# The output bias and half of the causal masks of the maxima go from TensorE to VectorE

## The chip, the core and the metric

The kernel runs on one core of one Trainium2 chip. The metric is the device time of one execution in microseconds; what is compared is the median of several executions. Of each kernel one execution is also profiled: it gives the span from the first to the last instruction, the busy time of every engine, and for each instruction when it ran and what it waited for.

## The reference

The input x has 4 sequences of 1024 rows of 256 numbers. Two residual blocks follow one another, both with layer norms in front and behind:

```
x = x + layernorm(attention(layernorm(x)) )      # 16 heads of 16, causal softmax, then  out @ Wo.T + bo
x = x + layernorm(ffn(layernorm(x)))             # silu(x W1.T) * (x W3.T), Walsh-Hadamard over 1024, then W2.T
```

Everything is float32. The attention scores are `q k / 4`, with minus infinity where the key comes after the query, and the bias `bo` is a vector of 256 numbers that is added to every row of the attention's output.

## The kernel before

**Groups and bodies.** Attention is worked off in 16 head groups t of four heads (NT = 16; four groups for each sequence). The program is an unrolled sequence of bodies, t = -1 to 20 (`each_body`). In body t the four engines work on several things at once, interleaved by a fixed plan of twelve steps s with two places each: the scores, the exponentials and the products with V of group t; the row maxima of group t+1; the front (layer norm, Q, K, V) of a later tile of 256 rows; the output projection ("attn") of tile t-4; and the feed-forward network of tile t-5 (eight "ffn" units and two "down" units). `plan_of(t)` gives the plan: EARLY plans up to body 3, FULL for bodies 4 to 10, LATE for 11 to 15, TAIL for 16 to 20. All four engines issue in that order, and they wait for one another by semaphores alone. Below, bodies 5 to 10 are called full bodies and 11 to 14 late bodies; body 4 has the FULL plan but no feed-forward network yet, and body 15 has no maxima.

**The maxima.** A causal softmax needs the maximum of each row first. For group t+1 the score matrix is formed in 24 pieces k = 0 to 23 (`piece`): a query block i of 128 rows, a key range that begins at 0 or 512, and a width w of 128 to 512 keys, for one pair p of the group's heads. For each piece TensorE does two matmuls side by side in different row halves of the array (`max_piece`, line 694), for two heads; VectorE reduces the two results, 128 x 2w numbers, to their negated maxima (`reduce_piece`, line 1045). Sixteen of the 24 pieces end on the diagonal. There `mask_piece` (line 704) adds minus 1e30 above the diagonal: for each of the two heads a bf16 matmul of an identity with a mask block of 128 x 128, accumulated onto the last 128 columns. A later pair of scores (line 717) is exponentiated by ScalarE (line 878) and multiplied with V (line 735).

**The banks.** All results but the products with V go through a ring of seven PSUM banks, laid out when the program is written (`ring_of_banks`): before TensorE writes, it waits until the last reader of those banks is done (`wait_for_banks`). So a reduction that ends late holds TensorE at the unit that is next to use its banks.

**The output projection.** For each tile and each half of its rows TensorE does six matmuls of 128 x 256 (line 602: values split in a high and a low part) and two more with a matrix of ones and a tile whose first row is the bias (line 657). When both halves are done, ScalarE copies the 128 x 512 result from PSUM to the tile `an` (line 838). VectorE takes the statistics of `an`, GpSimd the inverse deviation, ScalarE normalises it, and GpSimd adds it to the residual.

**Places that matter below.** In the FULL plan the pieces k = 4, 8, 10, 12 and 14 of the maxima are followed on TensorE by full-array matmuls: ffn unit 3, ffn unit 5, attn, ffn unit 6 and ffn unit 7; k = 19 by down unit 1; k = 0 by ffn unit 0 and k = 18 by the next scores. In the LATE plan k = 4 is followed by scores, k = 8 by ffn unit 4, k = 10 by attn, 12 and 14 by ffn units 6 and 7, and k = 19 by a product with V.

Of the kernel before, what the change touches and what calls it, by code (L numbers as in the profile page):

```python
# [20 lines left out]
F32 = mybir.dt.float32  # L21
# [6 lines left out]
P = 128  # L28
# [158 lines left out]


def second_of_four(t, k):
    return narrow_piece(t, k) and piece(t, k)[0] == 1  # L190
# [40 lines left out]
def block(nc, x, wqT, wkT, wvT, woT, bo, w1T, w3T, w2T, had, ident, upper, out):  # L231
    ctx = ExitStack()
    with ctx:
# [23 lines left out]
        wo = [sb(f"wo_{n}", [P, KC, D], F32R) for n in ("hi", "lo")]  # L257
        bo_r = [sb(f"bo_{n}", [P, D], F32R) for n in ("hi", "lo")]
        ones = sb("ones", [P, P], F32R)
        w13 = [sb(f"w13_{n}", [P, 2, KC, H], F32R) for n in ("hi", "lo")]  # L260
# [37 lines left out]

        hadF, upF, bo_row = On[:, 0, 0:P], On[:, 0, P:2 * P], On[0:1, 1, 0:D]
        raw_wo = raw[:, 1536:2048].rearrange("p (k n) -> p k n", k=KC)  # L300
# [74 lines left out]
        vg_set = sem("vg_set")  # L375
        m_full, m_red = sem("m_full"), sem("m_red")

# [33 lines left out]
        def _(sp):  # L411
# [150 lines left out]
            for dst, src in ((hadF, had), (upF, upper), (raw_wo, woT.rearrange("(k p) n -> p k n", p=P)),  # L562
                             (bo_row, bo.rearrange("(o n) -> o n", o=1))):
                sp.dma_start(dst, src).then_inc(rest_in, 16)
# [31 lines left out]
        def _(pe):  # L596
# [22 lines left out]
            def x_part(kind, j, i, n):  # L619
# [31 lines left out]
                elif kind == "attn":  # L651
                    if i == 0:
                        pe.wait_ge(c_ohi, c + 1)
                        pe.wait_ge(c_olo, c + 1)
                    split_products(half, oT, wo, slice(i * P, (i + 1) * P), slice(0, D), KC, stop=False)
                    for n in range(2):
                        mm = nc.tensor.matmul(half, ones[:], bo_r[n][:], start=False, stop=(n == 1))
                    done = c_attn
# [27 lines left out]
            def max_piece(t, par, k):  # L686
                p, i, r, k0, w, diag = piece(t, k)
                for part in NEEDS[maxima_shared(t)][k]:
                    pe.wait_ge(stacked[par][part][p], 32 * (t // 2 + 1))
                if not second_of_four(t, k):  # L690
                    wait_for_banks("max", k, t)
                for half in range(2):
                    lo = 64 * half
                    mm = nc.tensor.matmul(max_banks(k, t)[:, half, :], Qs[par][lo:lo + 48, p, i * P:(i + 1) * P],  # L694
                                          Ks[par][lo:lo + 48, p, k0:k0 + w], start=True, stop=not diag)
                    if not diag:
                        mm.then_inc(m_full, 1)

            def mask_piece(t, k):

                _, _, _, _, w, diag = piece(t, k)
                if diag:
                    for half in range(2):
                        nc.tensor.matmul(max_banks(k, t)[:, half, w - P:w], identB[:], maskB[:],  # L704
                                         start=False, stop=True).then_inc(m_full, 1)
# [84 lines left out]
            def bodies(t, *rest):  # L790
                if t == 4:
                    pe.wait_ge(w2_set, 1)
                    pe.wait_ge(lo_set, 5)
                    pe.wait_ge(w13_set, 3)
# [10 lines left out]
        def _(act):  # L805
# [3 lines left out]
            def x_reader(kind, j, n, reused=True):  # L809
# [22 lines left out]
                elif kind == "maxT":  # L832
                    act.wait_ge(m_T, after(m_T, 2 * u + j + 1))
                    act.wait_ge(mrow_in[j], after(mrow_in[j], 64 * u))
                    copy(mrow[:, j, :], whole[0:32, 0:P]).then_inc(m_row, 1)
                elif kind == "attn":
                    act.wait_ge(c_attn, after(c_attn, c + 1))
                    act.wait_ge(c_x1, after(c_x1, c))
                    copy(an, halves).then_inc(c_raw, 1)
                elif kind == "ln2T":  # L840
# [45 lines left out]
            def late_weights():  # L886
                act.wait_ge(rest_in, 64)
                act.wait_ge(small_set, 1)
                copy(bo_r[0][0:1, :], bo_row).then_inc(hi_set, 1)
                copy(wo[0][:], raw_wo).then_inc(hi_set, 1)  # L890
# [63 lines left out]
        def _(dve):  # L954
# [56 lines left out]
            def x_reader(kind, j, n):  # L1011
# [6 lines left out]
                elif kind == "qk":  # L1018
                    dve.wait_ge(a_qkhi, after(a_qkhi, 2 * a + j + 1))
                    hi, lo = front_qk(a, j)  # L1020
                    minus_hi(lo, halves, hi).then_inc(a_qklo, 1)
                elif kind == "ln2T":
                    dve.wait_ge(c_hi, c + 1)
# [12 lines left out]
            def reduce_piece(t, k):  # L1036
                p, i, r, k0, w, diag = piece(t, k)
                dve.wait_ge(m_full, 2 * NM * t + 2 * k + 2)
                dst = m0[:, :, i] if r == 0 else m1[:, :, i - 4]
                if narrow_piece(t, k):  # L1040
# [19 lines left out]
            def split(n):  # L1060
                dst, src, hi = ((wqk[1][:, :, 0:D], raw_q, wqk[0][:, :, 0:D]), (wqk[1][:, :, D:2 * D], raw_k, wqk[0][:, :, D:2 * D]),
                                (wv[1][:], raw_v, wv[0][:]), (bo_r[1][0:1, :], bo_row, bo_r[0][0:1, :]),
                                (wo[1][:], raw_wo, wo[0][:]))[n]
# [3 lines left out]
            def body(t, par, second, maxima, front, wo_stage, ffn_stage):  # L1067
# [4 lines left out]
                for s in range(NS):  # L1072
                    if (t, s) == (-1, 4):
                        split(3)
                        split(4)
                    m = (2 * s, 2 * s + 1) if maxima else ()
# [49 lines left out]
            nc.vector.memset(mhalf[:], -0.5)  # L1126
            nc.vector.memset(ones[:].bitcast(F32), 1.0)
            for n in range(2):
                nc.vector.memset(bo_r[n][:].bitcast(F32), 0.0)
            nc.vector.memset(spare[:], 0.0).then_inc(small_set, 1)  # L1130
# [158 lines left out]
```

## Time and profile before

| | |
|---|---|
| median of 3 executions (lowest, highest) | 932.66 us (931.1, 934.44) |
| the profiled execution | 931.87 us |
| its span, first to last instruction | 929.9 us |
| TensorE matmuls busy | 868.5 us, 93% of the span, 6928 instructions |
| VectorE busy | 641.6 us, 69%, 1306 instructions |
| ScalarE busy | 524.1 us, 56%, 909 instructions |
| GpSimd busy | 317.9 us, 34%, 533 instructions |

The span is what the instructions cover; the execution's own time has 2 us more around it. Busy time is the sum of the instructions' own durations. The matmuls of TensorE overlap one another, so its share says that it seldom stands still, and not that it could do no more.

### The profile page before, as it was taken

The page shows a single profiled execution, that of the slowest core. Times are in us where ns is not written, and L with a number is a line of the kernel's source. Part 1 is how long each engine was busy: PE and PEld are TensorE (multiplying, and loading weights), DVE is VectorE, ACT ScalarE, POOL GpSimd, SP SyncE. Part 2 cuts the span into 40 slices and gives each one's busy share as a digit, 9 for nine tenths or more (in the row PEclk, how much of TensorE's full clock was granted, in tenths as well). Part 3 has the DMA queues.
Part 4 walks back from the last instruction along what each step waited for, and adds up shares of the span by engine and source line. Part 5 has one row for each costly group of instructions (what it writes and reads, how often), then busy time and mean ns, then how long its engine had stood idle before and what let it go on. Part 6 is the DMA issues. An engine that isn't in the chain of part 4 may idle for free.

```text
span 929.9 us, 18845 instructions
## 1 busy us (share of the span) xinstructions
PE 868.5 (93%) x6928; PEld 587.5 (63%) x6928; DVE 641.6 (69%) x1306; ACT 524.1 (56%) x909; POOL 317.9 (34%) x533
## 2 busy tenths in 40 slices
PE   4988899899999999999999999999999999998996
PEld 4745445344476676667666676657565656688996
DVE  6767876868876777767677776776777684366553
ACT  3334665665656565656557565656566575744443
POOL 1217422322332323234242323333333434344444
PEclk9988999999999999999999999999999999999998
DMA  4656264243423232322324232122121212121100
GB/s 144 206 174 230 63 217 142 76 135 101 131 79 121 82 126 82 110 77 63 121 86 133 71 109 85 56 67 73 55 75 55 86 55 70 44 64 48 47 13 23
DMA packets 79308, 88.20 MB, mean 95 GB/s; under 512 B 12785, under 2 KB 61554, under 8 KB 79218
## 3 DMA queue, kind: packets, MB, share of 16 engines
q1 hardware_dynamic: 79218, 87.00, 29.7%
q8 instruction: 56, 0.92, 0.4%
q14 instruction: 34, 0.28, 0.1%
HBM read 48.43 MB, written 38.01 MB: 93 GB/s over the span
## 4 chain that ended last, share of the span: by engine, by line
PE 66%; DVE 13%; ACT 10%; issue 5%; POOL 3%; DMA 2%; SPq 1%; POOLq 0%; DVEq 0%; ACTq 0%
PE Rp L602 23%; PE Vp L735 12%; PE Rp L717 10%; PE Rp L679 8%; PE Rp L694 8%; DVE m L1045 6%; ACT Pt L878 6%; PE Rp L704 4%; ACT work L863 1%; DVE st L961 1%; POOL hh_lo L1188 1%; DVE work L1033 1%; DVE hw L1030 1%; POOL rs L1160 1%; DVE work L973 1%
## 5 line engine op out<-in xcount | busy, mean ns | idle before, releaser
L1045 DVE TENSOR_REDUCE m<-Rp 128x2 f32<-128x1024 f32 (+3 forms) x344 | 338.8, 1000 | 89.7 <-PE Rp L694 59.9
L878 ACT ACTIVATE Pt<-Rp 128x1024 f32<-128x1024 f32 (+2 forms) x352 | 292.0, 838 | 99.8 <-PE Rp L717 94.8
L717 PE MATMUL Rp<-Qs,Ks 50*128 50x512 f32 (+3 forms) x768 | 167.0, 439 | 6.2 <-DVE m L1045 3.2
L735 PE MATMUL Vp<-Pt,Vg 128*32 128x512 f32 (+3 forms) x1536 | 167.6, 501 | 3.0 <-POOL Pt L1176 2.5
L694 PE MATMUL Rp<-Ks,Qs 48*128 48x512 f32 (+3 forms) x768 | 146.4, 377 | 22.5 <-DVE m L1045 9.7
L717 PEld LDWEIGHTS Rp<-Qs,Ks 50*128 50x128 f32 x768 | 71.2, 185 | 146.0 <-issue 83.1
L1188 POOL TENSOR_TENSOR hh_lo<-work,hh_hi 128x256 fp32r<-128x256 f32 x128 | 93.3, 738 | 87.2 <-ACT hh_hi L807 87.0
L1030 DVE SCALAR_TENSOR_TENSOR hw<-work,Rp 128x256 f32<-128x256 f32 x128 | 53.7, 420 | 90.7 <-ACT work L848 79.6
L1173 POOL TENSOR_TENSOR spare_p<-spare_p 1x1 f32<-1x1 f32 x128 | 23.7, 185 | 258.3 <-ACT Pt L878 233.7
L602 PE MATMUL Rp<-nT_hi,w_hi 128*128 128x256 f32 x512 | 108.8, 294 | 0.0
L694 PEld LDWEIGHTS Rp<-Ks,Qs 48*128 48x128 f32 x768 | 75.1, 188 | 49.7 <-ACT Pt L878 22.3
L602 PE MATMUL Rp<-nT_lo,w_hi 128*128 128x256 f32 x512 | 101.2, 279 | 0.0
L602 PE MATMUL Rp<-nT_hi,w_lo 128*128 128x256 f32 x512 | 100.6, 278 | 0.0
L1160 POOL TENSOR_TENSOR rs<-ve,mhalf 128x2 f32<-128x2 f32 x64 | 44.5, 695 | 157.7 <-DVE ve L969 157.6
L848 ACT ACTIVATE work<-Rp 128x256 f32<-128x256 f32 x128 | 48.4, 378 | 69.0 <-PE Rp L602 69.0
L1176 POOL TENSOR_SCALAR_AFFINE_SELECT Pt<-Pt 128x512 f32<-128x512 f32 x128 | 80.4, 628 | 0.0
L602 PEld LDWEIGHTS Rp<-nT_hi,w_hi 128*128 128x128 f32 x512 | 77.7, 190 | 1.8 <-issue 1.2
L679 PE MATMUL Rp<-w_hi,hh_hi 128*128 128x256 f32 x256 | 74.7, 292 | 3.9 <-POOL hh_lo L1188 3.9
L602 PEld LDWEIGHTS Rp<-nT_hi,w_lo 128*128 128x128 f32 x512 | 78.0, 188 | 0.0
L602 PEld LDWEIGHTS Rp<-nT_lo,w_hi 128*128 128x128 f32 x512 | 77.9, 188 | 0.0
L807 ACT ACTIVATE work<-Rp 128x256 f32<-128x256 f32 (+2 forms) x50 | 23.9, 477 | 88.3 <-PE Rp L679 71.1
L704 PE MATMUL Rp<-maskB,identB 128*128 128x128 bf16 x512 | 73.6, 226 | 0.0
(117 smaller groups left out, 1296.9 us busy)
## 6 DMA issues: line engine op xcount, KB each, us to landing
Qs<-qk_scratch SPq DMA_DIRECT2D x136, 96.0 KB, 2.2
Ks<-qk_scratch SPq DMA_DIRECT2D x136, 96.0 KB, 2.2
o_scratch<-On SPq DMA_DIRECT2D x32, 256.0 KB, 2.4
qk_scratch<-qk_hi SPq DMA_DIRECT2D x28, 256.0 KB, 3.2
qk_scratch<-qk_hi SPq DMA_DIRECT2D x12, 512.0 KB, 2.8
qk_scratch<-qk_lo SPq DMA_DIRECT2D x24, 256.0 KB, 3.2
work<-in_x SPq DMA_DIRECT2D x21, 256.0 KB, 2.9
work<-o_scratch SPq DMA_DIRECT2D x32, 128.0 KB
```

The lines of the kernel that those rows point to most:

```text
L602: mm = nc.tensor.matmul(dst, left[lh][:, k, lcols], right[rh][:, k, rcols], start=(n == 0), stop=stop and n == 3 * k_chunks - 1)
L679: mm = nc.tensor.matmul(half, hh[lh][:, k, j * P:(j + 1) * P], w2[rh][:, k, :], start=(k == 0 and m == 0), stop=(k == NF - 1 and m == 2))
L694: mm = nc.tensor.matmul(max_banks(k, t)[:, half, :], Qs[par][lo:lo + 48, p, i * P:(i + 1) * P], Ks[par][lo:lo + 48, p, k0:k0 + w], start=T ...
L704: nc.tensor.matmul(max_banks(k, t)[:, half, w - P:w], identB[:], maskB[:], start=False, stop=True).then_inc(m_full, 1)
L717: mm = nc.tensor.matmul(pair("score", 2 * s + p, t)[:, half, at:at + n], Ks[par][lo:lo + 50, pp, kb * P:(kb + 1) * P], Qs[par][lo:lo + 50, ...
L735: mm = nc.tensor.matmul(Vp[32 * h:32 * h + 32, CH - n:CH], Vg[par][:, kb, h, :], Pt[:, s % 2, h, 0:n], start=(kb == 0), stop=(kb == 4 * c ...
L878: nc.scalar.activation(Pt[:, s % 2, 2 * p:2 * p + 2, 0:n], pair("score", 2 * s + p, t)[:, :, 0:n], ACT.Exp, scale=SCALE).then_inc(exp_done, 1)
L1030: nc.vector.scalar_tensor_tensor(hw[:, j % 2, :], th[:, j % 2, :], 1.0, whole[:, 0:QT], ALU.add, ALU.mult)\
L1045: nc.vector.tensor_reduce(dst[:, 2 * p:2 * p + 2], pair("max", k, t)[:, :, 0:w], AX.X, ALU.max, negate=True)\
L1160: nc.gpsimd.tensor_tensor(rs[:, n, :], ve[:, n, :], mhalf[:], ALU.pow).then_inc(s_rs, 1)
L1176: nc.gpsimd.affine_select(out=v, in_=v, compare_op=ALU.is_ge, fill=0.0, base=0, pattern=[[0, HG], [1, P]], channel_multiplier=-1).then_inc ...
L1188: nc.gpsimd.tensor_tensor(hh[1][:, j, :], hf[:, j % 2, :], hh[0][:, j, :].bitcast(F32), ALU.subtract)\
```

## The change

The bias: it is no longer multiplied on TensorE. A tile `bias` of 128 x 256 is filled once by a DMA that repeats the vector over all partitions; the tiles `ones` and `bo_r`, their memsets, the split of the bias in two parts (one small copy on ScalarE, one subtraction on VectorE) and the two matmuls for each half tile go. VectorE, in place of ScalarE, takes the result of the projection out of PSUM, and adds the bias as it does.

The masks: for groups t from 5 to 15, eight of the sixteen diagonal pieces are masked by VectorE (`vector_masks`): those of width 128 (k = 0, 4, 8, 14) and the last two query blocks of both pairs (k = 10, 12, 18, 19). VectorE adds the mask block to the last 128 columns of both heads, in place in PSUM, signals itself, waits for that signal, and then reduces as before. The two mask matmuls of these pieces go. The other eight pieces, and all of the groups up to 4, are masked as before. In the diff the first edit of the kind "attn" is ScalarE's, the second VectorE's.

```diff
+def vector_masks(t, k):
+
+    return t >= 5 and piece(t, k)[5] and (piece(t, k)[1] >= 6 or piece(t, k)[4] == P)
+
+
+def masked_ahead(t, k):
+
+    return sum(vector_masks(u, j) for u in range(t + 1) for j in range(NM if u < t else k + 1))
...
-        bo_r = [sb(f"bo_{n}", [P, D], F32R) for n in ("hi", "lo")]
-        ones = sb("ones", [P, P], F32R)
+        bias = sb("bias", [P, D])
...
-                             (bo_row, bo.rearrange("(o n) -> o n", o=1))):
+                             (bias[:], bo.rearrange("(o n) -> o n", o=1).to_broadcast([P, D]))):
...
-                    split_products(half, oT, wo, slice(i * P, (i + 1) * P), slice(0, D), KC, stop=False)
-                    for n in range(2):
-                        mm = nc.tensor.matmul(half, ones[:], bo_r[n][:], start=False, stop=(n == 1))
+                    mm = split_products(half, oT, wo, slice(i * P, (i + 1) * P), slice(0, D), KC)
...
-                if diag:
+                if diag and not vector_masks(t, k):
                     for half in range(2):
                         nc.tensor.matmul(max_banks(k, t)[:, half, w - P:w], identB[:], maskB[:],
...
-                elif kind == "attn":
-                    act.wait_ge(c_attn, after(c_attn, c + 1))
-                    act.wait_ge(c_x1, after(c_x1, c))
-                    copy(an, halves).then_inc(c_raw, 1)
+                elif kind == "attn":
+                    dve.wait_ge(c_attn, after(c_attn, c + 1))
+                    dve.wait_ge(c_x1, after(c_x1, c))
+                    nc.vector.tensor_tensor(an, halves, bias[:].rearrange("p (o d) -> p o d", o=1).to_broadcast([P, 2, D]), ALU.add)\
+                      .then_inc(c_raw, 1)
...
                 dve.wait_ge(m_full, 2 * NM * t + 2 * k + 2)
+                if vector_masks(t, k):
+                    block = max_banks(k, t)[:, :, w - P:w]
+                    nc.vector.tensor_tensor(block, block, maskB[:].rearrange("p (o q) -> p o q", o=1).to_broadcast([P, 2, P]), ALU.add)\
+                      .then_inc(m_msk, 1)
+                    dve.wait_ge(m_msk, masked_ahead(t, k))
...
-            nc.vector.memset(ones[:].bitcast(F32), 1.0)
-            for n in range(2):
-                nc.vector.memset(bo_r[n][:].bitcast(F32), 0.0)
```

In VectorE's order the new add stands where attn's reader stands: in the FULL and LATE plans between the reductions of k = 10 and k = 11, in the TAIL plan ahead of the shift of the last layer norm and of the statistics of `an`.

## Rows read from the trace of the kernel before

**Rows 1.** The page's second part: TensorE's granted clock, tenths, 40 slices.

```profile
PEclk9988999999999999999999999999999999999998
```

**Rows 2.** Windows of a full and a late body: length, busy us (instructions) by engine, clock, DMA.

```profile
371.30:424.80 53.50, 52.62 (x436) 35.89 (x437) 38.58 (x83) 32.13 (x57) 17.72 (x31) 1.00 0.30 96
639.00:693.00 54.00, 52.29 (x433) 33.56 (x432) 38.64 (x76) 31.54 (x58) 18.54 (x34) 1.00 0.22 64
```

**Rows 3.** Chain of waits, full body: start, us, what; k=8 mask, bias, exp before k=19.

```profile
381.82 0.22 PE Rp L704 x2
...
387.68 0.24 PE Rp L657 x2
...
404.35 0.82 ACT Pt L878
```

**Rows 4.** TensorE's timeline, masked piece of 512 (k=7), from its scores: start, duration.

```profile
378.45 0.33 PE L717 MATMUL Rp<-Qs,Ks 50*128 50x128 f32 x2
...
379.41 0.28 PE L602 MATMUL Rp<-xT_lo,wqk_hi 128*128 128x256 f32 x1
```

**Rows 5.** TensorE's timeline, the same with a piece of 512 without mask (k=22).

```profile
412.89 0.33 PE L717 MATMUL Rp<-Qs,Ks 50*128 50x128 f32 x2
...
413.77 0.40 PE L602 MATMUL Rp<-wv_lo,xT_hi 128*128 128x256 f32 x2
```

**Rows 6.** TensorE's timeline: pieces ahead of products with V, masked (k=7), unmasked (k=13).

```profile
690.96 0.45 PE L694 MATMUL Rp<-Ks,Qs 48*128 48x512 f32 x2
...
691.55 0.62 PE L735 MATMUL Vp<-Pt,Vg 128*32 128x256 f32 x5
...
393.40 0.40 PE L694 MATMUL Rp<-Ks,Qs 48*128 48x512 f32 x2
393.73 0.64 PE L735 MATMUL Vp<-Pt,Vg 128*32 128x512 f32 x4
```

**Rows 7.** VectorE's timeline, full body, after the reduction of k=8.

```profile
383.93 0.42 DVE L1030 SCALAR_TENSOR_TENSOR hw<-work,Rp 128x256 f32<-128x256 f32 x1 [0.82 <-ACT work L848]
384.38 0.42 DVE L1033 TENSOR_TENSOR work<-hw,Rp 128x256 f32<-128x256 f32 x1
384.72 0.68 DVE L1045 TENSOR_REDUCE m<-Rp 128x2 f32<-128x512 f32 x1
```

**Rows 8.** Groups by line and shape: busy us, mean ns; VectorE's 128x512 from PSUM.

```profile
L956 DVE TENSOR_TENSOR qk_lo<-Rp,qk_hi 128x512 fp32r<-128x512 f32 x28 | 19.3, 689 | 22.9 <-ACT qk_hi L807 22.9
```

**Rows 9.** VectorE's timeline, full body: the reduction of k=11.

```profile
389.60 1.23 DVE L1045 TENSOR_REDUCE m<-Rp 128x2 f32<-128x1024 f32 x1 [1.64 <-PE Rp L694]
```

**Rows 10.** VectorE's timeline, late body: before and at the reduction of k=8.

```profile
692.90 1.29 DVE L1005 TENSOR_TENSOR work<-work,oT_hi 128x512 f32<-128x512 f32 x1
694.12 0.41 DVE L1045 TENSOR_REDUCE m<-Rp 128x2 f32<-128x256 f32 x1
```

**Rows 11.** TensorE's timeline, late body: first matmul of ffn unit 5; scores 12.

```profile
694.92 0.48 PE L602 MATMUL Rp<-nT_hi,w_hi 128*128 128x256 f32 x2
...
701.67 0.50 PE L717 MATMUL Rp<-Qs,Ks 50*128 50x512 f32 x2
```

**Rows 12.** ScalarE's timeline, late body: the copy of attn and the exponential behind it.

```profile
699.71 0.60 ACT L807 ACTIVATE work<-Rp 128x512 f32<-128x512 f32 x1 [0.82 <-PE Rp L657]
...
700.51 1.01 ACT L878 ACTIVATE Pt<-Rp 128x1024 f32<-128x1024 f32 x1
```

**Rows 13.** Chain of waits in a late body and in body 4: start, us, what.

```profile
712.24 1.14 DVE m L1045
...
246.41 1.14 DVE m L1045
```

**Rows 14.** ScalarE's timeline at a full body's start.

```profile
417.20 1.08 ACT L863 ACTIVATE work<-work,nmr,rs 128x256 f32<-128x256 f32 x2
```

**Rows 15.** VectorE's timeline in the tail: the shift ahead of attn's statistics.

```profile
844.07 0.16 DVE L991 SCALAR_TENSOR_TENSOR nmr<-mv,rs 128x2 f32<-128x2 f32 x1 [0.81 <-POOL rs L1160]
```

**Rows 16.** ScalarE's timeline at the program's start: the split of V's weights.

```profile
10.63 0.63 ACT L807 ACTIVATE wv_hi<-Pt 128x512 fp32r<-128x512 f32 x1 [0.69 <-DMA Pt<-in_wvT]
```

More of the change, by code:

```diff
@@ L297, in block @@
         raw_q, raw_k, raw_v = (raw[:, i * 512:(i + 1) * 512].rearrange("p (k n) -> p k n", k=KC) for i in range(3))
-        hadF, upF, bo_row = On[:, 0, 0:P], On[:, 0, P:2 * P], On[0:1, 1, 0:D]
+        hadF, upF = On[:, 0, 0:P], On[:, 0, P:2 * P]
         raw_wo = raw[:, 1536:2048].rearrange("p (k n) -> p k n", k=KC)
@@ L375, in block @@
         vg_set = sem("vg_set")
-        m_full, m_red = sem("m_full"), sem("m_red")
+        m_full, m_msk, m_red = sem("m_full"), sem("m_msk"), sem("m_red")
         m_all, m_hi, m_cat, m_T, m_row = (sem(n) for n in ("m_all", "m_hi", "m_cat", "m_T", "m_row"))
@@ L694, in max_piece @@
                     mm = nc.tensor.matmul(max_banks(k, t)[:, half, :], Qs[par][lo:lo + 48, p, i * P:(i + 1) * P],
-                                          Ks[par][lo:lo + 48, p, k0:k0 + w], start=True, stop=not diag)
-                    if not diag:
+                                          Ks[par][lo:lo + 48, p, k0:k0 + w], start=True, stop=not diag or vector_masks(t, k))
+                    if not diag or vector_masks(t, k):
                         mm.then_inc(m_full, 1)
@@ L792, in bodies @@
                     pe.wait_ge(w2_set, 1)
-                    pe.wait_ge(lo_set, 5)
+                    pe.wait_ge(lo_set, 4)
                     pe.wait_ge(w13_set, 3)
@@ L888, in late_weights @@
                 act.wait_ge(small_set, 1)
-                copy(bo_r[0][0:1, :], bo_row).then_inc(hi_set, 1)
                 copy(wo[0][:], raw_wo).then_inc(hi_set, 1)
@@ L1061, in split @@
                 dst, src, hi = ((wqk[1][:, :, 0:D], raw_q, wqk[0][:, :, 0:D]), (wqk[1][:, :, D:2 * D], raw_k, wqk[0][:, :, D:2 * D]),
-                                (wv[1][:], raw_v, wv[0][:]), (bo_r[1][0:1, :], bo_row, bo_r[0][0:1, :]),
+                                (wv[1][:], raw_v, wv[0][:]),
                                 (wo[1][:], raw_wo, wo[0][:]))[n]
@@ L1074, in body @@
                         split(3)
-                        split(4)
                     m = (2 * s, 2 * s + 1) if maxima else ()
```

## The prediction

> **What bounds the kernel now.** I first read the clock line of the page: TensorE has its upper level, 2.4 GHz, nearly everywhere; the slices at 8 and 9 are at the start and at the end [rows 1]. So durations of the middle can be added up. Then the windows, one body each: a full body takes 53.5 us, of which TensorE's matmuls cover 52.6 and VectorE's work 38.6; a late body is alike, 54.0 with 52.3 and 38.6 [rows 2]. VectorE has 15 us a body to spare, TensorE one. Then the chain of waits through a full body: nearly all of its steps are matmuls that follow one another, and the mask pairs (0.22 us each) and the bias pairs (0.24) stand in it [rows 3]. Its exceptions say where TensorE's time is not what counts: the scores' exponential ahead of k=19 (0.82 us), during which TensorE waits, so what it does meanwhile, the mask of k=18, is free [rows 3]; and the body's start, where ScalarE works off the normalisation of y and two exponentials in a row [rows 14], so the mask of k=0 is free as well. In late bodies and in body 4 the chain runs for some us through VectorE instead, up to a reduction that TensorE's next scores wait for [rows 13].
>
> **What a mask pair is worth on TensorE.** The chain's 0.22 us is cut from modelled ends of matmuls that overlap, so I measure by starts. From the first matmul of the scores to the third full-array matmul behind the piece: with the mask 379.41 - 378.45 = 0.96 us [rows 4], without it 413.77 - 412.89 = 0.88 us [rows 5]; the shapes are the same. A mask pair ahead of a full-array matmul thus costs 0.08 us. I read this so: the weights of the next full-array matmul have to be loaded in any case, and behind the mask pair that load is hidden. Ahead of a product with V, whose weights are narrow, the pair costs its whole length: the V product starts 691.55 - 690.96 = 0.59 us behind the masked piece, and 393.73 - 393.40 = 0.33 us behind an unmasked one, which makes 0.26 us [rows 6]. The widths of 128 and 384 have no unmasked counterpart in the trace: I take 0.07 for them, between 0.03 and the chain's 0.22. The Trainium skill, "TensorE: Matmul & The Clock Gate", section on the back-to-back issue gap, gives a stream of weight load and matmul pairs about 81 ns each at 128 columns; by that a mask pair would be an estimated 0.16 us everywhere, twice what rows 4 and 5 show, and a full body would gain some 0.5 us more than I count below.
>
> **What a bias pair is worth.** Two matmuls in the middle of twelve full-array ones of the same length: 0.24 us in the chain [rows 3], and nothing hides behind them. Four per tile: 0.48 us, of which I take 0.47.
>
> **What VectorE pays.** A mask is an addition over 128 x 256 numbers, from PSUM and back into PSUM, and then a wait for itself. No row shows VectorE writing to PSUM. The nearest: an operation of this length that reads PSUM, 0.42 us, whose follower waits for it and starts 384.38 - 383.93 = 0.45 us after it; without such a wait the next starts 384.72 - 384.38 = 0.34 us later [rows 7]. I take 0.46; the lower bound is 0.34, the upper bound the 0.69 of twice the length [rows 8]. The Trainium skill, "VectorE: DVE Perf Modes", section on the drain, says that a semaphore between two VectorE operations costs nothing; rows 7 show 0.11 us. By the skill the mask would cost 0.34 and a late body would save the 0.11 us that it loses at k=8 below. The bias add is 128 x 512 from PSUM, like the 0.69 us of rows 8, and starts its follower 0.6 us later.
>
> **Full bodies (5 to 10).** On the path are the masks of k = 4, 8, 10, 12, 14 and 19, all ahead of full-array matmuls: 6 x 0.07 = 0.42, and the bias 0.47: 0.89 us. VectorE's additions are hidden if its idle times hold them. Behind k=8 it waits 0.82 us for ScalarE's tanh [rows 7]: 0.46 fits. Between k=10 and k=11 it waits 1.64 us [rows 9]; now the mask of k=10 (0.46) and the bias add (0.6) lie there, and attn ends 0.6 sooner, which leaves about 0.0: the reduction of k=11 starts as soon as its piece is ready, as before. That place is the tightest, and at 0.69 a mask it would lose about 0.15 us. Behind the pair k = 18 and 19, 2 x 0.46 later, TensorE has 3 us of down unit ahead of the next user of those banks. Six bodies: 6 x 0.89 = 5.3 us.
>
> **Late bodies (11 to 14).** At k=8 VectorE comes late in any case: a multiplication of 1.29 us lies ahead of the reduction, which runs from 694.12 to 694.53 [rows 10]; ffn unit 5 needs that bank at 694.92 [rows 11]. With the mask the reduction ends at 694.12 + 0.46 + 0.41 = 694.99, and unit 5 starts at about 695.03: 0.11 us lost, and the gain of k=8 with it. Then mask and bias save 0.07 + 0.47, so 0.43 is left. ScalarE gives something back here: its copy of attn (0.60 us, from 699.71) pushes the exponential to 700.51 [rows 12], and scores 12 wait for that until 701.67 [rows 11]; without the copy the exponential can start 0.8 us sooner and the scores' own wait of about 0.2 goes. Then k=12 0.07 and k=19, ahead of a product with V, 0.26. k=14 and 18 lie in the stretch where VectorE and ScalarE set the pace [rows 13]: nothing. 0.43 + 0.2 + 0.07 + 0.26 = 0.96 us; four bodies 3.8 us. At 0.69 a mask it would be 0.6, at 0.34 it would be 1.1.
>
> **The rest.** Body 4: the bias saves 0.47 up to the stretch in which VectorE sets the pace [rows 13], and the masks of k = 18 and 19 (2 x 0.46) come right behind that stretch and take it back: 0, between -0.5 and +0.5. Body 15: bias 0.47. Body 16, the first of the tail: 0.47. Bodies 17 to 19: the statistics of `an` stand behind a shift that waits 0.81 us for GpSimd [rows 15], so neither the earlier end of attn nor the add shows: 0, at most 3 x 0.47 = 1.4. The start: the memsets that go (0.7 us on VectorE) stand ahead of work that ScalarE takes up only when V's weights have landed, at 10.63 [rows 16]: 0; if that cover were gone, 0.7. The bias DMA is now 128 KB in place of 1 KB, the last load in SP's first batch, and no one needs it before body -1: 0. The statistics, GpSimd's steps and the next tile's DMAs move along with attn.
>
> **Sum.** 5.3 + 3.8 + 0 + 0.5 + 0.5 = 10.1 us from the profiled execution's 931.87: 921.8. That execution is 0.8 us below the median, so the median would be about 922.5 us, 1.1% faster.
>
> **Rivals.** First, the masks are worth the chain's 0.22 us everywhere: a full body gains 6 x 0.22 + 0.47 = 1.79, a late one about 1.2 (k=8 stays bound by VectorE), together 10.7 + 4.8 + 1.0 = 16.5, median 916. For it speaks the chain and rows 6, against it rows 4 and 5. Second, writing into PSUM makes the mask dearer, 0.69 us or more: 6 x 0.74 + 4 x 0.6 + 1.0 - 0.5 = 7.3, median 925; at 1.0 us a mask the late bodies gain nothing and body 4 loses one: about 4 gained, 928.5. For it speaks that no row shows such a write, against it that all reads of PSUM at this length agree on 0.42. Third, no change beyond 0.3%: the places that I call free of VectorE's delays, above all k=10 with the bias add, turn into waits of 0.7 us a body; 10 x 0.7 = 7 of the 10.1 us are gone, median 930. Against it are the idle times of rows 7 and 9. Fourth, slower: TensorE, with less to do, is granted its lower level, 1.2 GHz, at times, as in the lower slices of the page, which lie where it had stood idle [rows 1]. A slice (929.9 / 40 = 23.2 us) at 9 tenths lacks 2.3 us of clock. If each full and late body lost as much, 23 us less the 10 gained would make it 945; from six such bodies on it is over 0.3% slower. Against it: a late body has matmuls in 52.3 of its 54.0 us and keeps 1.00 [rows 2], and loses 1 us of both.
>
> **Chances and range.** A measurement of this kernel tells about 0.3%, 2.8 us, from no change. The forecast (918.5 to 926.5) 0.52, the full price of the masks 0.15, a dear VectorE write with a gain of 3 to 6 us 0.13, no change 0.12, slower 0.08. Faster: 0.52 + 0.15 + 0.13 = 0.80. Eight in ten lie between 914.5, which holds the full price, and 929.5, which holds the dear write.
>
> **What the profile after would show.** Matmuls of line 704's kind 512 - 176 = 336, bias matmuls none; a new VectorE group of 88 additions with a mean between 0.35 and 0.5 us, and one of 16 at 0.69. A full body at 52.6 us, a late one 1 us shorter than before; in late bodies ffn unit 5 waiting for the reduction of k=8. The step on the masks is wrong if full bodies fall by 1.5 us or more; the one on VectorE if the additions take over 0.6 us or the chain of a full body goes through reductions that it does not go through now; the whole if the clock line has new lower slices between its ends.

## The result, and the profile after

The changed kernel took 929.13 us (median of 9; 923.5 to 931.67), the kernel before 934.13 us on the same occasion (median of 9; 931.1 to 937.1): ratio 0.9941, 95% interval 0.9919 to 0.9962: faster by 5.5 us by the ratio, by 5.0 by the medians. The sign is as forecast, the size about half of the 10.1 us. On two later occasions the same kernel had ratios of 0.9914 (0.989 to 0.9938) and 0.992 (0.9895 to 0.9946). The profiled execution took 923.5 us with a span of 921.4, 8.5 us below that of before. Three single executions of later runs (1028.96, 1502.5 and 4207.17 us) are left out of all numbers below.

The page of the changed kernel, busy time by engine and the granted clock (answers to [rows 1]):

```profile
PE 850.6 (92%) x6688; PEld 572.7 (62%) x6688; DVE 701.0 (76%) x1406; ACT 516.0 (56%) x892; POOL 318.9 (35%) x533
...
PEclk9978999999999999999999999999999999999999
```

Its groups by line and shape, VectorE's additions, and TensorE's masks that are left:

```profile
L1048 DVE TENSOR_TENSOR Rp<-Rp,maskB 128x256 f32<-128x256 f32 x88 | 37.4, 425 | 7.0 <-PE Rp L701 6.7
...
L1027 DVE TENSOR_TENSOR work<-Rp,bias 128x512 f32<-128x512 f32 x16 | 11.1, 691 | 2.9 <-PE Rp L611 2.9
```

```profile
L711 PE MATMUL Rp<-maskB,identB 128*128 128x128 bf16 x336 | 48.6, 227 | 0.0
```

Writing into PSUM costs VectorE nothing extra: 0.425 us, like the reads of the same length in [rows 7]. The windows of two full bodies and a late one, here cut at the bodies' own starts, and last the same late body (13) in the kernel before (answers to [rows 2]):

```profile
362.40:415.00 52.60, 51.30 (x416) 34.81 (x412) 43.89 (x92) 31.60 (x56) 17.68 (x31) 1.00 0.31 97
415.00:468.30 53.30, 51.77 (x416) 35.09 (x413) 43.96 (x92) 31.60 (x56) 17.70 (x31) 1.00 0.31 96
...
671.70:720.50 48.80, 46.72 (x376) 30.29 (x372) 40.89 (x81) 29.30 (x52) 17.07 (x30) 1.00 0.23 67
```

```profile
677.10:727.00 49.90, 48.19 (x399) 31.41 (x394) 35.78 (x72) 29.74 (x53) 17.00 (x30) 1.00 0.22 66
```

The prediction took 54.0 us for a late body, but the window of [rows 2] is cut across two; a late body of the kernel before is 49.9 us long, and the changed one is 1.0 us shorter, not 5. VectorE works 5 us more in each body; body 7 takes 52.6 us, the forecast's length, and body 8, with the same work, 53.3. For all bodies I take the start of the first scores in each trace (from body 16 on the start of attn, and for the last row that of the last ffn unit 0) and compare body lengths with the first profile of before. Microseconds gained, by stretch:

| stretch | forecast | change, three profiles | bias alone | masks alone | no additions | chosen, two profiles |
|---|---|---|---|---|---|---|
| up to body 4's start | 0 | 0.3, -0.9, -0.3 | 0.1 | -1.9 | -1.1 | -1.1, -0.6 |
| body 4 | 0 | -0.8, -0.8, -0.8 | 0.5 | -2.7 | 0.6 | -0.9, -0.9 |
| bodies 5 to 10 | 5.3 | 3.9, 4.2, 3.8 | 2.3 | 1.6 | 5.2 | 4.6, 4.6 |
| bodies 11 to 14 | 3.8 | 3.8, 3.6, 4.2 | 2.7 | 1.4 | 5.1 | 3.9, 3.8 |
| body 15 | 0.5 | 0.4, 0.4, 0.3 | 0.4 | -0.2 | 0.4 | -0.6, -0.4 |
| body 16 | 0.5 | 2.0, 2.3, 2.1 | 0.9 | 1.3 | 2.2 | 1.8, 2.2 |
| bodies 17 to 19 | 0 | -1.5, -1.3, -1.0 | -1.1 | -0.4 | -1.3 | -0.5, 0.0 |
| rest | 0 | 0.4, 0.4, 0.0 | 0.5 | 0.4 | 0.4 | 0.5, 0.4 |
| span | 10.1 | 8.5, 7.8, 8.3 | 6.4 | -0.5 | 11.4 | 7.8, 9.0 |

A second profile of the kernel before agrees with its first within 0.15 us in each of bodies 4 to 10 and 0.6 in every stretch. Some entries hold TensorE's lower level, 1.2 GHz, which one execution has and another has not: -1.5 in body 3 (masks alone, both of the chosen version; it stands in the row up to body 4's start) and about -1.4 in body 4 of the same three. The first bodies also vary by 1 us either way; the second of the change and the one without additions, at -0.9 and -1.1, have another 3.4 us at the lower level, at 42 us. The rest repeats.

### The profile page after: what moved, and what is told of

Same layout as the page of the kernel before. It is cut to its first block, busy times and chain, and to the rows that moved or that the text cites. A ratio compares the mean times of both kernels' runs of the same rounds, so it can differ in the third digit from the quotient of the medians.

```text
span 921.4 us, 18448 instructions
## 1 busy us (share of the span) xinstructions
PE 850.6 (92%) x6688; PEld 572.7 (62%) x6688; DVE 701.0 (76%) x1406; ACT 516.0 (56%) x892; POOL 318.9 (35%) x533
## 4 chain that ended last, share of the span: by engine, by line
PE 65%; DVE 15%; ACT 9%; issue 6%; POOL 3%; DMA 1%; SPq 1%; POOLq 0%; DVEq 0%; ACTq 0%
PE Rp L611 22%; PE Vp L742 12%; PE Rp L724 10%; PE Rp L686 8%; PE Rp L701 8%; DVE m L1057 6%; ACT Pt L881 6%; PE Rp L711 3%; DVE st L963 2%; ACT work L866 2%; POOL hh_lo L1196 1%; DVE hw L1037 1%; DVE work L1040 1%; DVE work L975 1%; POOL rs L1168 1%
## 5 line engine op out<-in xcount | busy, mean ns | idle before, releaser
L611 PEld LDWEIGHTS Rp<-nT_hi,w_hi 128*128 128x128 f32 x512 | 77.3, 188 | 11.4 <-issue 8.5
L686 PE MATMUL Rp<-w_lo,hh_hi 128*128 128x256 f32 x256 | 71.3, 278 | 0.0
L686 PE MATMUL Rp<-w_hi,hh_lo 128*128 128x256 f32 x256 | 71.2, 278 | 0.0
```

Source lines behind the costliest of these rows:

```text
L611: mm = nc.tensor.matmul(dst, left[lh][:, k, lcols], right[rh][:, k, rcols], start=(n == 0), stop=stop and n == 3 * k_chunks - 1)
L686: mm = nc.tensor.matmul(half, hh[lh][:, k, j * P:(j + 1) * P], w2[rh][:, k, :], start=(k == 0 and m == 0), stop=(k == NF - 1 and m == 2))
```

## The experiments

**Both kernels again.** No edit: e1_before is the kernel before, e2_after and e10_after are the changed one.

> The kernel before, unchanged, timed against itself so that the granted clock of each of its executions is seen. Theory A (the change takes 6 to 7 us out of the program, and TensorE's lower level comes and goes in both kernels alike): ratio 1.000 within 0.003, and clocks from execution to execution spread as those of the changed kernel, 0.971 to 0.987. Rival (less work on TensorE brings more time at its lower level, which eats part of the gain): all clocks here at 0.983 to 0.987, no execution above 936 us.

> The changed kernel once more, with a second profile. Theory A: ratio about 0.993 (0.991 to 0.996), the profile's bodies 5 to 14 as in the first one: full bodies 0.3 to 0.9 us shorter than before, late bodies 1.0 us shorter; the medians of both kernels' clocks within 0.002 of one another. Rival (lower level more often): its median clock 0.005 or more below that of the kernel before; its fastest executions 8 us under the fastest of before, its median only 4 to 5.

> The changed kernel a third time, for its clocks. So far 6 of its 15 executions had a clock under 0.980, and 4 of 36 of the kernel before on the same two occasions whose clocks are known. If the change itself brings the lower level: again about 4 in 10 under 0.980, and a ratio of 0.993 to 0.995. If it was chance: about 1 in 10, ratio 0.991 to 0.992. In both cases executions at 0.984 to 0.987 take 923 to 926 us.

Measured: e1_before 932.94 us, ratio 1.000 (0.9984 to 1.0015); e2_after 924.81 us, e10_after 924.81 us, ratios as above. Of 68 executions of the kernel before whose clocks are listed 6 had a mean clock under 0.980 (on the second occasion 3 of 34, where the expectation has 4 of 36); of the changed kernel 5 of 9 on the first occasion, then 1 of 6 and 0 of 6. At 0.984 or above the medians are 932.4 us (44 executions) and 924.3 us (12): 8.0 us apart. Under 0.980 they are 935.5 (6) and 930.7 us (6). So the first occasion's small gain goes with its lower clocks (those of the kernel before were not listed then), and it did not come again; 0 of 6 on the last occasion is what its expectation called chance. All 21 executions together have a median of 925.86 us, before 932.99 (68).

**The bias alone and the masks alone.** In the first, VectorE masks nothing:

```diff
-    return t >= 5 and piece(t, k)[5] and (piece(t, k)[1] >= 6 or piece(t, k)[4] == P)
+    return False
```

> The bias part alone, all masks on TensorE. Theory A: 0.46 us in each of bodies 5 to 14, 0.2 more in each of the four late ones, 0.5 in each of bodies 4, 15 and 16, and a loss of 0.5 in each of bodies 17 to 19: 4.6 + 0.8 + 1.5 - 1.5 = 5.4 us, ratio 0.994; full bodies all shorter by the same 0.4 to 0.5, without the pattern of 0.3 and 0.9. Rival (the additions on VectorE, of which this one is the longest, make body 4 and the tail lose): body 4 loses 0.8 here too, 4 us in all, ratio 0.996. If the tail's loss came from the masks (it can not, by A: the tail has none), it would be gone here.

Measured: 926.51 us, ratio 0.9927 (0.9909 to 0.9944). The full bodies gain 0.33 to 0.44 each, without a pattern, body 4 0.5, the late ones 0.69 on the mean, and bodies 17 to 19 lose 1.1 though there are no masks. Theory A held, with 0.39 on the mean of the full bodies for its 0.46. The second is the kernel before with the change's mask edits only:

```diff
+                if vector_masks(t, k):
+                    block = max_banks(k, t)[:, :, w - P:w]
...
+                      .then_inc(m_msk, 1)
+                    dve.wait_ge(m_msk, masked_ahead(t, k))
```

> The masks alone, the bias as before on TensorE and ScalarE. Theory A: 0.3 us in each full body, 0.3 in each late one, body 4 loses 1.3, tail unchanged: 1.8 + 1.2 - 1.3 = 1.7 us, ratio 0.998. The loss of 0.36 us ahead of the scores' maxima k=13 in bodies 6 and 8 needs both parts and is gone. Rival (masks worth the chain's 0.22 us each): 6 x 1.3 + 4 x 0.6 = 10 us, ratio 0.989. Rival (masks worth nothing, everything gained comes from the bias): ratio 1.000 or above.

Measured: 931.03 us, ratio 0.9973 (0.9957 to 0.9988), as theory A had it in sum; both rivals fell. Body 4 loses 1.3 besides its 1.4 of clock, as expected. But bodies 6 and 8 gain -0.04 and -0.08 here and 5, 7, 9 and 10 0.37 to 0.46: the loss does not need the bias, the masks alone make it. There my expectation was wrong.

**No additions.** Neither engine masks those 88 pieces:

```diff
-                if vector_masks(t, k):
-                    block = max_banks(k, t)[:, :, w - P:w]
...
-                    dve.wait_ge(m_msk, masked_ahead(t, k))
```

> The changed kernel without VectorE's 88 mask additions: these pieces are masked by neither engine, which leaves that part of the computation out. Theory A (what the additions cost lies in body 4, in bodies 6 and 8, and at k=8 of the late bodies): body 4 gains about 0.5 us over before, bodies 6 and 8 0.8, late bodies 1.1 to 1.3, the other full bodies 0.8 to 0.9 as with the change: 1.3 + 1.0 + 0.8 = 3 us less than the change. Rival (the additions cost everywhere, and a mask pair is worth 0.22 us on TensorE): full bodies gain 1.3 us or more, 8 us less than the change.

Measured: 920.59 us, ratio 0.9876 (0.9849 to 0.9902). The full bodies gain 5.2 us, the forecast's 5.3; each 0.78 to 0.98. So TensorE's side had been priced right in sum, near 0.07 a mask and not the chain's 0.22, and the additions take 1.2 us from full bodies, 1.2 from late ones (5.1 less 3.9) and 1.4 from body 4. In bodies 6 and 8 most of what comes back lies at one place. TensorE's timeline of body 8 in the changed kernel, scores 13 and the maxima k=13 (in brackets the engine's idle time and its releaser), and VectorE's before it:

```profile
444.33 0.50 PE L724 MATMUL Rp<-Qs,Ks 50*128 50x512 f32 x2
445.09 0.50 PE L701 MATMUL Rp<-Ks,Qs 48*128 48x512 f32 x2 [0.26 <-DVE m L1057]
```

```profile
439.41 0.96 DVE L1057 TENSOR_REDUCE m<-Rp 128x2 f32<-128x768 f32 x1
440.29 0.69 DVE L1027 TENSOR_TENSOR work<-Rp,bias 128x512 f32<-128x512 f32 x1
440.98 1.23 DVE L1057 TENSOR_REDUCE m<-Rp 128x2 f32<-128x1024 f32 x1
...
443.26 0.42 DVE L1048 TENSOR_TENSOR Rp<-Rp,maskB 128x256 f32<-128x256 f32 x1
443.72 1.23 DVE L1057 TENSOR_REDUCE m<-Rp 128x2 f32<-128x1024 f32 x1
```

The reduction of k=11 follows the bias add at once, as forecast; the statistics of `an` come next, then the mask of k=12 and its reduction, which ends at 444.95. The ring of seven banks gives k=13 both banks of k=12 in body 6 and one of them in body 8; in 5, 7, 9 and 10 it gives it others. With the additions out, k=13 there starts 0.36 and 0.42 us sooner against the scores ahead of it.

**Masks of k=10 and k=12 back on TensorE.**

```diff
-    return t >= 5 and piece(t, k)[5] and (piece(t, k)[1] >= 6 or piece(t, k)[4] == P)
+    return t >= 5 and piece(t, k)[5] and (k in (18, 19) or piece(t, k)[4] == P)
```

> The changed kernel, but the masks of k=10 and k=12 stay on TensorE. Theory A (in bodies 6 and 8 the maxima k=13 use the banks of k=12, whose reduction comes late because two masks and the bias add lie ahead of it): no wait at k=13, bodies 6 and 8 gain 0.7 to 0.8 us over before in place of 0.3; the others lose the two masks' gain, 0.15 to 0.2 each: 0.8 - 8 x 0.17 = -0.6, that is 0.6 us slower than the change. Rival (the wait is the scores' exponential or the bias add alone): bodies 6 and 8 stay at 0.2 to 0.3, 1.6 us slower than the change.

Measured: 925.41 us, ratio 0.9925 (0.9895 to 0.9955). Body 8 gains 0.81 in place of 0.3, body 6 0.54 in place of 0.2 to 0.35, the other four 0.71 to 0.76 in place of 0.74 to 0.98. Theory A in its parts, though in body 6 only half of the loss comes back; the sum over full bodies, 4.25 us, is not worse than the change's 3.8 to 4.2 as A had it, so in the full bodies these two masks are worth nothing on VectorE.

**Masks from group 6 on.**

```diff
-    return t >= 5 and piece(t, k)[5] and ...
+    return t >= 6 and piece(t, k)[5] and ...
```

> The changed kernel, but VectorE masks from group 6 on, so that body 4 has none of its masks. Theory A (in body 4 VectorE sets the pace, the masks lie on its path): body 4 gains 0.5 us over before, as with the bias alone, in place of losing 0.8; the other bodies as with the change: 1.3 us less than the changed kernel, 8 to 9 us less than before at an equal clock. Rival (whichever body first has the masks pays for them): body 5 loses what body 4 no longer does, and the time is that of the changed kernel.

Measured: 925.14 us, ratio 0.9909 (0.9887 to 0.9931); by this time alone it can't be told from the change. In the profiled execution body 4 shows -0.9, but 1.4 us of it are lost by scores 5, at the lower level; from there on it goes as with the bias alone, and the losses that the change has from the last layer norm's transposes on (0.35, 0.92 and 0.3 us at ln2T, scores 21 and maxima 22) are gone. Body 5 gains 0.87 as with the change: the rival fell. VectorE's timeline of body 4, from the mask of k=18 on, with the change (first), and from the normalisation on without the additions (second):

```profile
246.62 0.41 DVE L1048 TENSOR_TENSOR Rp<-Rp,maskB 128x256 f32<-128x256 f32 x1
247.07 0.96 DVE L1057 TENSOR_REDUCE m<-Rp 128x2 f32<-128x768 f32 x1
247.95 1.18 DVE L975 TENSOR_SCALAR work<-x,mv,rs 128x256 f32<-128x256 f32 x2
249.05 0.42 DVE L1048 TENSOR_TENSOR Rp<-Rp,maskB 128x256 f32<-128x256 f32 x1
249.50 2.36 DVE L1057 TENSOR_REDUCE m<-Rp 128x2 f32<-128x1024 f32 x2
```

```profile
248.87 0.72 DVE L975 TENSOR_SCALAR work<-x,mv,rs 128x256 f32<-128x256 f32 x2
249.50 2.35 DVE L1052 TENSOR_REDUCE m<-Rp 128x2 f32<-128x1024 f32 x2
```

Two additions, 0.92 us, and besides the normalisation between them takes 1.18 us in place of 0.72. GpSimd's timeline of the changed kernel says what runs at that time:

```profile
248.13 0.27 POOL L1181 TENSOR_TENSOR spare_p<-spare_p 1x1 f32<-1x1 f32 x1 [1.77 <-ACT Pt L881]
...
248.35 0.62 POOL L1184 TENSOR_SCALAR_AFFINE_SELECT Pt<-Pt 128x512 f32<-128x512 f32 x1
```

Moved by one addition, the normalisation meets GpSimd's mask; in the kernel before it ended as that began. No run turned the order there, but the fourteen profiles agree: the second half of the normalisation of body 4 takes 0.86 or 0.87 us in all seven with additions there and 0.40 in all seven without. And where the two meet without any addition, in body 15 of the kernel before, it is as long (VectorE, then GpSimd):

```profile
807.54 1.18 DVE L973 TENSOR_SCALAR work<-x,mv,rs 128x256 f32<-128x256 f32 x2 [2.23 <-POOL rs L1160]
```

```profile
807.62 0.63 POOL L1176 TENSOR_SCALAR_AFFINE_SELECT Pt<-Pt 128x512 f32<-128x512 f32 x1
```

The like of it was tried in the tail, next.

**GpSimd's addition behind VectorE's shift.** In bodies 17 to 19 the trace shows the same kind of meeting. VectorE and GpSimd in body 17 of the changed kernel, the shift of `an` and the residual's addition to y:

```profile
836.56 1.24 DVE L993 SCALAR_TENSOR_TENSOR nmr<-mv,rs 128x2 f32<-128x2 f32 x1
```

```profile
836.48 1.30 POOL L1190 TENSOR_TENSOR work<-work,x 128x512 f32<-128x512 f32 x1
```

In the kernel before the shift took 0.16 us and GpSimd's addition began 0.13 us after it:

```profile
846.18 0.16 DVE L991 SCALAR_TENSOR_TENSOR nmr<-mv,rs 128x2 f32<-128x2 f32 x1
```

```profile
846.31 1.29 POOL L1182 TENSOR_TENSOR work<-work,x 128x512 f32<-128x512 f32 x1 [0.16 <-ACT work L863]
```

The shift has not moved against the statistics ahead of it. But without the bias matmuls ffn unit 0 and ScalarE's normalisation of y behind it come 0.5 us sooner, so GpSimd, which has just made the deviation that the shift waits for, finds its addition ready and goes on with it at once. The edit:

```diff
+                        if 17 <= t <= 19:
+                            pool.wait_ge(c_nmr, c + 1)
                         add_y(y)
```

> The changed kernel, but in bodies 17 to 19 GpSimd's addition of the residual to y waits until VectorE's shift of an is done. Theory A (there VectorE's shift, two inputs from SBUF, stands still behind that addition, which now begins just ahead of it): the shift takes 0.16 us again in place of 1.24, the addition starts 0.1 to 0.3 us later, and bodies 17 to 19 are 0.3 to 0.6 us shorter each than with the change, 1.2 us in all; bodies up to 16 as with the change. Rival (the bias add itself makes the statistics of an late): the shift short or long, the bodies stay as with the change within 0.2 us.

Measured: 925.58 us, ratio 0.9932 (0.9896 to 0.9968). Body 17 of this version:

```profile
839.61 0.16 DVE L993 SCALAR_TENSOR_TENSOR nmr<-mv,rs 128x2 f32<-128x2 f32 x1
```

```profile
839.85 1.29 POOL L1190 TENSOR_TENSOR work<-work,x 128x512 f32<-128x512 f32 x1 [0.28 <-DVE nmr L993]
```

The three shifts take 0.16 us again, and bodies 17 to 19 lose 0.65 us in place of 1.0 to 1.5. The standstill is shown: the shift takes 1.23 or 1.24 us three times in every profile of a version without bias matmuls and without this edit (eight), and 0.16 in the six others. What it costs the bodies is less sure: the edit gives back about half of what theory A counted, two other versions without it lose only 0.85 and 0.9, and the masks alone, whose shifts are short, lose 0.4. The rest of the tail's loss is not explained. By its time alone this version can't be told from the change. The Trainium skill, "SBUF — State Buffer", section "Who interferes with whom", states that a VectorE instruction with two inputs from SBUF and a GpSimd instruction that reads SBUF share a read interface, and that whichever starts first blocks the other for its whole length. These rows agree: the shift that stands behind an addition begun 0.08 us sooner ends with it, at 837.80 and 837.78 us, and takes 0.16 us when the order is turned.

**All sixteen masks on VectorE.**

```diff
-    return t >= 5 and piece(t, k)[5] and (piece(t, k)[1] >= 6 or piece(t, k)[4] == P)
+    return t >= 5 and piece(t, k)[5]
```

> All sixteen masks of each group from group 5 on are VectorE's, 176 additions in place of 88. Theory A (VectorE is hidden only where it idles): full bodies gain at most another 0.2 us on TensorE and lose it again ahead of the scores that wait for late reductions; late bodies, in which VectorE sets the pace from k=14 on, lose 0.46 us for each of the masks there, 1 to 2 us each; body 4 loses 2 us more: 5 to 10 us slower than the change, 930 to 935. Rival (VectorE, with 10 us of idle time left in a full body, hides them all): another 0.3 us gained in each body, 922.

Measured: 938.88 us, ratio 1.0071 (1.0047 to 1.0094): slower than before, by more than theory A had it. The full bodies lose 3.5 us against before instead of gaining 3.9, the late ones 1.9 instead of gaining 3.9; body 4, for which A had 2 us more, loses less than with the change once 1.2 us of lower level are taken off. TensorE's waits for VectorE's reductions over the span (us in total, times, longest), this kernel and then the change:

```profile
PE Rp L701 <- DVE m L1057: 13.4, 23, 1.1
PE Rp L724 <- DVE m L1057: 12.3, 22, 1.1
...
PE Rp L611 <- DVE m L1057: 6.4, 11, 1.0
```

```profile
PE Rp L701 <- DVE m L1057: 10.1, 21, 0.8
PE Rp L724 <- DVE m L1057: 7.0, 17, 1.0
```

**A chosen version, twice.**

```diff
+    return t >= 6 and k in ((12, 14, 19) if t > 11 else (4, 8, 14, 19) if t in (7, 9) else (4, 8, 10, 12, 14, 19))
...
+                        if 17 <= t <= 19:
+                            pool.wait_ge(c_nmr, c + 1)
```

> The change with what the earlier runs showed to cost taken back: masks on VectorE from group 6 on and only at k = 4, 8, 10, 12, 14, 19 (full bodies), without 10 and 12 for groups 7 and 9, only at 12, 14, 19 in late bodies, and GpSimd's addition to y behind the shift of an in bodies 17 to 19. Theory A: over the changed kernel 1.3 us in body 4, 0.4 in each of bodies 6 and 8, 0.2 in each late body, 0.8 in the tail: 3.7 us less, about 921.5 us and ratio 0.988 at an equal clock. Rival (the costs move to other places as the order of work shifts): within 1 us of the changed kernel.

> The chosen version a second time. Its first profile lost 1.0 us at the end of body 15 to a transfer that landed 2 us later than elsewhere, and 2.9 us to TensorE's lower level in bodies 3 and 4, which have nothing of the choice. Theory A: without those it is 3 us faster than the changed kernel body by body (body 4 plus 0.5 over before, bodies 6 and 8 plus 0.6 to 0.7, late bodies 0.8 to 1.2, bodies 17 to 19 no more than 0.5 lost), about 921.5 us, ratio 0.988. Rival (the late transfer belongs to the choice): body 15 loses 1 us again, ratio 0.990.

Measured: 923.81 and 923.33 us, ratios 0.9902 (0.9881 to 0.9923) and 0.9903 (0.9883 to 0.9923). Faster than before; against the change, 1.2 us by the medians of the later occasions (923.6 of 12, 924.8 of 12), the intervals do not tell them apart. Theory A's 3.7 us less thus does not show in the times; without the 2.9 us that the lower level takes in bodies 3 and 4 the two profiles' spans are 2.5 and 3.7 us ahead of the mean of the change's three. Bodies 6 and 8 gain 0.62 to 0.70 and the tail loses 0.0 to 0.5, as meant; the late bodies gain no more than with the change; and body 15 loses 0.6 and 0.4 both times, as the rival of the second run had it: the normalisation of the attention's output waits for a transfer. SP's queue and VectorE in the second of these profiles, and SP's queue with the change (e10_after), start and duration:

```profile
801.68 0.32 SPq L498 DMA_DIRECT2D r_scratch<-dr  x1
804.70 1.21 SPq L502 DMA_DIRECT2D oT_hi<-r_scratch  x2
```

```profile
808.30 0.69 DVE L1007 TENSOR_TENSOR work<-work,oT_hi 128x512 f32<-128x512 f32 x1 [6.65 <-DMA oT_hi<-r_scratch]
```

```profile
801.68 0.32 SPq L498 DMA_DIRECT2D r_scratch<-dr  x1
803.15 1.21 SPq L502 DMA_DIRECT2D oT_hi<-r_scratch  x2
```

From the same start the load follows the store of the reciprocals 3.0 us later in place of 1.5. Why stays open, and that it belongs to the choice is not shown: at this place the gap is 2.3 and 2.4 us in the two profiles of the kernel before, and in bodies 16 to 18 it is 2.7 us or more in all fourteen.

## Why the prediction was half right

**What held.** The bias: TensorE gains 0.45 to 0.5 us ahead of scores 11 in nearly every body of all versions without its matmuls. Yet a full body keeps only 0.39 of it (bias alone). The masks on TensorE: about 0.10 at the next full-array matmuls, of which up to 0.06 is given back at the scores behind them, and at k=19 in most bodies all of it. Without additions the full bodies gain 5.2 for 5.3 us, in which two sizes cancel: the bias 2.3 for 2.8, the masks the other 2.9 for 2.5. That refutes the first rival. The price on VectorE: a reduction starts 0.46 us behind the start of its mask (443.26 to 443.72), the value taken. The second rival, a dear write, fell. Late bodies: 3.6 to 4.2 for 3.8 us, though by two errors that cancel: without additions they would gain 5.1 and not 4.6 (4 x 1.14, the 0.96 and what was taken off at k=8), and the additions cost 0.3 us a body, where 0.11 and the lost 0.07 had been counted. About 0.2 of it lies at the place foretold, ffn unit 5 behind the reduction of k=8, and 0.1 at the product with V behind k=11, which had not been counted. VectorE and then TensorE's weight load and matmul in body 13 (answers to [rows 10, 11]):

```profile
687.46 1.29 DVE L1007 TENSOR_TENSOR work<-work,oT_hi 128x512 f32<-128x512 f32 x1
688.68 0.42 DVE L1048 TENSOR_TENSOR Rp<-Rp,maskB 128x256 f32<-128x256 f32 x1
689.13 0.43 DVE L1057 TENSOR_REDUCE m<-Rp 128x2 f32<-128x256 f32 x1
```

```profile
689.61 0.30 PEld L611 LDWEIGHTS Rp<-nT_hi,w_hi 128*128 128x128 f32 x2 [0.20 <-DVE m L1057]
...
689.61 0.51 PE L611 MATMUL Rp<-nT_hi,w_hi 128*128 128x256 f32 x2
```

**What failed.** First, "VectorE's additions are hidden if its idle times hold them" was tested at k=8, at k=10 and 11 and at the pair 18 and 19, by the rows of one full body. k=12, behind the bias add and two masks, was not, and which bank's reader TensorE waits for differs from body to body: in bodies 6 and 8 k=13 waits for the reduction of k=12, and they lose about 0.5 us each, most of the 1.3 us by which the full bodies fall short. The third rival, waits behind VectorE, thus came in part: about 0.5 us in two full bodies and 0.3 in the late ones, and not at k=10. Second, body 4, "0, between -0.5 and +0.5", was -0.8 in all three profiles. The forecast's own terms, 0.47 less 2 x 0.46, already make -0.45 and not 0; the two additions cost what was counted, and the normalisation between them 0.46 us more, beside GpSimd. Third, "Bodies 17 to 19: ... neither the earlier end of attn nor the add shows: 0" was -1.0 to -1.5: what shows is the earlier ffn unit 0, which lets GpSimd begin ahead of VectorE; that is about half of the loss, and the rest stays open. All three are steps in which I asked when the moved instruction would be ready, and not whom its neighbours would meet.

**What came for nothing.** Body 16 gained 2.0 to 2.3 for 0.5. Both profiles of before, and that of the bias alone, have the lower level at its start; none of the eleven with those masks off TensorE has. That was luck: it was not foreseen, body 16 has no masks, and its cause stays open. The clock line of [rows 1] could not show it: it prints 9 for anything from nine tenths up, and 3.2 us at 0.57 leave a slice of 23.2 us at 0.94. Windows across the end of body 15 in the changed kernel, and in the kernel before:

```profile
806.40:811.20 4.80, 3.35 (x37) 1.54 (x36) 3.56 (x10) 2.24 (x6) 1.46 (x3) 1.00 0.00 0
811.20:814.40 3.20, 3.18 (x27) 3.20 (x28) 1.45 (x3) 1.46 (x4) 1.30 (x1) 1.00 0.24 87
```

```profile
814.00:818.80 4.80, 3.40 (x37) 1.58 (x35) 3.46 (x10) 2.20 (x6) 1.45 (x3) 1.00 0.02 6
818.80:822.00 3.20, 3.14 (x16) 3.17 (x17) 0.00 (x0) 1.42 (x3) 1.27 (x1) 0.57 0.23 84
```

TensorE did the same ahead of it, 3.4 of 4.8 us with 37 matmuls, and then had 1.00 in one kernel and 0.57 in the other. What this is worth: with the masks alone body 16 gains 1.3 us, though nothing in it was changed, and with the change 1.1 to 1.4 more than with the bias alone (0.9). That is no saving of work. So the three sums are: forecast 10.1; in the profiles 7.8 to 8.5, of which 1.1 to 1.4 are this clock, so that some 3 us of the forecast did not come (1.3 in the full bodies, 0.8 in body 4, 1.0 to 1.5 in bodies 17 to 19); on the first occasion 5.5 by the ratio, with the lower clocks of that occasion.

**The clock as a rival.** The fourth rival had the level fall in every full and late body, 945 us. In the profiles the windows of bodies 5 to 15 show 1.00 throughout, before and after. Where profiled executions differ is earlier, at the starts of bodies 3 and 4 (lower in six of the fourteen, none of them of the two kernels themselves); windows of body 3 in the second profile of the chosen version:

```profile
180.00:184.00 4.00, 3.57 (x24) 1.97 (x28) 2.91 (x11) 3.28 (x5) 1.81 (x5) 0.80 0.49 149
184.00:187.40 3.40, 3.40 (x24) 1.35 (x16) 2.10 (x4) 1.16 (x2) 0.51 (x2) 0.74 0.01 4
```

Such a body is 1.5 us longer. Body 3 is the same in both kernels, and in the first profile of before the same stretch has 1.00 with matmuls in 3.59 of its first 4 us. Whether the change makes such executions more frequent (6 of 21 have a mean clock under 0.980 against 6 of 68, 5 of the 6 on one occasion; 13 of 59 in the runs of the other versions, which leans the same way) is open.

## What to carry to other kernels

When work moves to an engine that idles, walk the buffers as well as the idle times: look at every body for the unit that waits on the moved engine's last result, since a ring of buffers makes a delay free in one turn and not in the next. Look at each two-input SBUF instruction of VectorE beside GpSimd before and after: a neighbour that comes a few tenths of a microsecond sooner turned 0.16 us into 1.24 here. A delay of an engine is not yet a delay of the kernel: of those 3.2 us in three bodies at most 1.5 showed. A price on a pipelined engine is to be read from start to start of the same pattern with and without the item (0.07), not from the chain's pieces (0.22). And cut the windows of a forecast at the bodies' own starts.

## What the runs showed of the hardware

VectorE adds in place in PSUM at the price of a read, 0.425 us for 128 x 256. A two-input instruction of VectorE on SBUF stood still for 1.1 us behind a GpSimd addition that began 0.08 us before it. An operation of 128 x 256 on SBUF took 0.86 us in place of 0.40 beside GpSimd's mask, with and without the change. And the same stretch of TensorE's work, 3.4 of 4.8 us busy, was followed by its upper level in the changed kernel and by its lower one in the kernel before.
